# Far keys gathered as fp32 rows and turned by a rank table, in a kernel of sparse attention and windowed layers

## The edit

The 512 latents and the softplus of the rope channels, in both orders of the halves, are kept as 96 fp32 rows a token, so that one fp32 product with an fp32 one-hot gathers both parts of a key. VectorE multiplies the gathered unit by a table of cosines and sines by rank as it takes it out of PSUM, for all sixteen units; the table of turned keys in the bridge, its products and its splits are gone. A unit is now 32 tokens x 32 ranks rather than 8 ranks x 128 tokens. Each token has one score product, of 96 x 32 keys against its eight queries and an identity that brings the values along; GpSimd places the queries. The diagonal reductions become one copy. The queries stay in fp32 and are moved within the chip's SBUF by eighteen transfers in the bridge; the loads of split queries in the attention are gone. For the far half of a unit's one-hots, the last tile is skipped where it cannot be picked.

```diff
-                    for w in range(NW_T):
-                        at = i * P + WIN * w
-                        last = mm(k.Wb[:, (NW_T * i + w) * 32:(NW_T * i + w + 1) * 32], k.xnT[:, at:at + P],
-                                  W("dkv4", 0, CKV), start=True, stop=True)
+                    mm(k.Wb[:, 96 * i:96 * i + 96].rearrange("p (a d) -> p a d", d=32),
+                       k.xnT[:, i * P + WIN:i * P + WIN + P], k.gather_w, start=True, stop=True)
+                for i in range(TILES):
+                    last = mm(k.Wb[:, 96 * TILES + 32 * i:96 * TILES + 32 * i + 32], k.xnT[:, i * P:i * P + P],
+                              W("dkv4", 0, CKV), start=True, stop=True)
...
             def keep_indices(i):
-                link(ve.tensor_copy(idx_f[:, :], idx_u[:, :]))
                 if i == 0:
+                    link(ve.tensor_copy(idx_f[:, :], idx_u[:, :]))
                     link(ve.tensor_tensor(idx_f[:, :], idx_f[:, :], C("keep0"), ALU.mult))
-                    link(ve.tensor_tensor(idx_f[:, :], idx_f[:, :], C("fill0"), ALU.add))
-                link(ve.transpose(idx_t[:, :], idx_f[:, :]))
-                ins = ve.tensor_copy(k.idx_h[:, i, :], idx_t[:, :])
+                    ins = ve.tensor_tensor(k.idx_h[:, i, :], idx_f[:, :], C("fill0"), ALU.add)
+                else:
+                    ins = ve.tensor_copy(k.idx_h[:, i, :], idx_u[:, :])
                 if i < TILES - 1:
                     ins.then_inc(a.far_idx_kept, 1)
...
             def keep_windows():
                 dve.wait_ge(rW.full, rW.nth("ckvs"))
-                ve.tensor_copy(k.ckvS[:, :, :, :], k.Wb[:, 0:TILES * NW_T * 32].rearrange("p (i w d) -> p i w d", w=NW_T, d=32)
-            def value_rest():
+                ve.tensor_copy(k.GW[:, :], k.Wb).then_inc(a.ckvs_ready, 1)
+
+            def gathered_softplus():
-                dve.wait_ge(a.value_mid, 1)
-                ve.tensor_tensor(k.CX[:, :, 64:96], vrest[:, :, :], k.CX[:, :, 32:64], ALU.subtract).then_inc(a.value_lo, 1)
+                dve.wait_ge(a.gk_log, 1)
+                ve.scalar_tensor_tensor(k.G[:, :, 0:64], k.G[:, :, 0:64], 0.0, gk_tmp, ALU.max,
+                                        ALU.add).then_inc(a.gk_soft, 1)
 
...
-            def turn(m):
-                bank, r, split = rank_bank(m)
-                e = m % 2
-                r.start(pe, rank_job(m, 0), split, 3 * (m // 2) + 3)
-                mm(bank, k.soft_kr[32:64, 0, tile(m // 2)], k.rot_tab[:, e * 512:(e + 1) * 512],
-                   start=True, stop=True, skip_group_check=True).then_inc(r.full, 1)
-
-            def take_off(m, q):
-
-                bank, r, split = rank_bank(m)
-                pe.wait_ge(split, 3 * (m // 2) + q + 1)
-                r.more(rank_job(m, q + 1))
-                mm(bank.rearrange("p (r d) -> p r d", d=32), C("neg_bf").bitcast(BF), rank_dst(m, q),
-                   start=False, stop=True, skip_group_check=True).then_inc(r.full, 1)
-
...
+            def move_rope(c):
+                sp.wait_ge(a.qa_ready, c + 1)
+                for hh in range(GR):
+                    for row in (0, 32):
+                        sp.dma_start(k.QS[row:row + 32, GR * c + hh, :], qa[32 * hh:32 * hh + 32, c, :]).then_inc(a.q_moved, 16)
+
+            def move_content():
+                sp.wait_ge(a.content_kept, 2)
+                for par in range(2):
+                    sp.dma_start(k.QS[64:96, :, :].rearrange("p (a b) t -> p b a t", b=2)[:, par, :, :],
+                                 k.q_loc[32 * par:32 * par + 32, :, :]).then_inc(a.q_moved, 16)
+
+            move_rope(0)
+            move_content()
...
-            def gather_content(n):
-
-                i = n // QTR
+            def gather(n):
+
+                i = n // OCT
+                reg, r = gathered(n)
                 pe.wait_ge(a.onehot_ready, n + 1)
-                rZ.start(pe, f"gc{n}", a.kc_ready, n + 1)
+                r.start(pe, f"g{n}", *copied(n))
                 for e in range(2):
-                    for j in range(i + 1):
-                        last = mm(k.Z[0:96, e, :], k.CX[:, j, :], onehot[:, n % 2, j, e * 512:(e + 1) * 512],
-                                  start=(j == 0), stop=(j == i))
-                last.then_inc(rZ.full, 1)
-
-            def gather_rope(n):
-
-                i, q = n // QTR, n % QTR
-                rY.start(pe, f"gr{n}", a.kr_far_ready, n + 1)
-                for r in range(RB):
-                    for j in range(i + 1):
-                        last = mm(k.Y[0:96, r // 4, (r % 4) * P:(r % 4 + 1) * P], k.XR[:, j, q * RB + r, :],
-                                  onehot[:, n % 2, j, r * P:(r + 1) * P], start=(j == 0), stop=(j == i))
-                last.then_inc(rY.full, 1)
+                    tiles = range(i + 1) if e or not i else range(i)
+                    for j in tiles:
+                        last = mm(reg[0:96, e, :], k.G[:, j, :], onehot[:, n % 2, j, e * 512:(e + 1) * 512],
+                                  start=(j == 0), stop=(j == tiles[-1]))
+                last.then_inc(r.full, 1)
 
...
-            def far_scores(i, o):
-
-                reg, r = quad_region(i, o)
-                r.start(pe, f"fs{i}.{o}", a.far_ready, OCT * i + o + 1)
-                if i == 0 and o == 0:
-                    pe.wait_ge(a.stack_ready, 1)
-                if o == 0:
-                    pe.wait_ge(a.kc_ready, QTR * (i + 1))
-                    pe.wait_ge(a.kr_far_ready, QTR * (i + 1))
-                    pe.wait_ge(a.q3_loaded0, 96 * (i + 1))
-                if o == OCT // 2:
-                    pe.wait_ge(a.q3_loaded1, 96 * (i + 1))
-                for q in range(8):
-                    t, out = 8 * o + q, reg[:, q // 4, (q % 4) * P:(q % 4 + 1) * P]
-                    mm(out, KC[:, i % 2, t, :], q3c[:, :, GR * t:GR * t + GR], start=True, stop=False)
-                    last = mm(out[:, 0:96], KR[:, i % 2, t, :], q3r[:, :, GR * t:GR * t + GR], start=False, stop=True)
+            def far_scores(n):
+
+                reg, r = far_bank(n)
+                keys, ready = keys_of(n)
+                r.start(pe, f"fs{n}", a.far_ready, n + 1)
+                pe.wait_ge(*ready)
+                pe.wait_ge(a.q_ready, n + 1)
+                for u in range(8):
+                    for g in range(GR):
+                        t = 8 * g + u
+                        last = mm(reg[32 * g:32 * g + 32, u, :], keys[:, t, :], QX[:, n % OCT, t, :], start=True, stop=True)
                 last.then_inc(r.full, 1)
 
...
+            def place_queries(n):
+
+                i, o = n // OCT, n % OCT
+                far_read(pool, n - OCT)
+                picked = k.QS[:, :, tile(i)].rearrange("p h (g o u) -> p g u h o", g=GR, u=8)[:, :, :, :, o]
+                nc.gpsimd.tensor_copy(QX[:, n % OCT, :, 0:HEADS].rearrange("p (g u) h -> p g u h", g=GR), picked).then_inc(a.q_ready, 1)
...
             def one_hots(n):
-                i = n // QTR
+                i = n // OCT
+                reg, r = gathered(n)
                 dve.wait_ge(loads[n % 2], 16 * (n // 2 + 1))
                 if n >= 2:
-                    dve.wait_ge(a.kr_far_ready, n - 1)
+                    dve.wait_ge(r.full, r.nth(f"g{n - 2}"))
                 for j in range(i + 1):
-                    last = ve.tensor_scalar(onehot[:, n % 2, j, :], idxb[n % 2], C("iota")[:, j:j + 1], None, ALU.is_equal)
+                    cols = slice(512, 1024) if i and j == i else slice(0, 1024)
+                    last = ve.tensor_scalar(onehot[:, n % 2, j, cols], idxb[n % 2][:, cols], C("iota")[:, j:j + 1], None,
+                                            ALU.is_equal)
                 last.then_inc(a.onehot_ready, 1)
 
-            def keep_rope(n):
-                i, q = n // QTR, n % QTR
-                dve.wait_ge(rY.full, rY.nth(f"gr{n}"))
-                if n:
-                    dve.wait_ge(a.kr_far_ready, n)
-                ve.tensor_copy(KR[:, i % 2, :, :].rearrange("p t (g r) -> p t g r", g=GR)[:, :, :, q * RB:(q + 1) * RB],
-                               k.Y[0:96, :, :].rearrange("p a (r g t) -> p t g (a r)", g=GR, t=32)).then_inc(a.kr_far_ready, 1)
+            def keep_keys(n):
+                reg, r = gathered(n)
+                keys, _ = keys_of(n)
+                dve.wait_ge(r.full, r.nth(f"g{n}"))
+                far_read(dve, n - OCT)
+                ve.tensor_tensor(keys, reg[0:96, :, :].rearrange("p a (t r) -> p (a t) r", r=FAR),
+                                 k.rank_tab.unsqueeze(1).broadcast_to([96, UT, FAR]), ALU.mult).then_inc(a.keys_kept, 1)
 
...
-            def take_scores(i, o):
-
-                reg, r = quad_region(i, o)
-                dve.wait_ge(r.full, r.nth(f"fs{i}.{o}"))
-                dve.wait_ge(a.vfar_ready, OCT * i + o + 1)
-                for g in range(GR):
-                    part = reg[32 * g:32 * g + 32, :, :].rearrange("p a (q c) -> p (a q) c", c=P)[:, :, 0:96]
```

(248 more changed lines are left out.)

438 lines of the change are left out of this document (101 added, 337 removed).

## The program it belongs to

```python
c_kv = x @ W_dkv                                             # 32 wide
_, idx = jax.lax.top_k(I, kk)                                # kk = 96
key_c = (c_kv @ W_uk)[bi, idx].reshape(B_, L_, kk, N_HEAD, D_HEAD)
value = (c_kv @ W_uv)[bi, idx].reshape(B_, L_, kk, N_HEAD, D_HEAD)
...
kr_sel = (x @ W_kr)[bi, idx]
angles_k = jnp.arange(kk, dtype=jnp.float32)[:, None] * theta[None, :] + delta
key_r = _pope(kr_sel, angles_k[None, None, :, :])            # softplus, then the turn by rank
...
scores = (jnp.einsum('bhld,bhlkd->bhlk', q_c, k_c) + jnp.einsum('bhld,blkd->bhlk', q_r, key_r)) * scale
attn = jax.nn.softmax(scores.astype(jnp.float32), axis=-1).astype(v.dtype)
```

## Baseline

| what | value |
|---|---|
| time, median of 3 (lowest to highest) | 1181.49 us (1178.93 to 1184.9) |
| profiled execution, its span | 1184.1 us |
| TensorE busy | 965.1 us, 81% |
| VectorE busy | 802.6 us, 68% |
| ScalarE busy | 657.0 us, 55% |
| GpSimd busy | 269.7 us, 23% |
| one-hot, 128x1024 f16 to bf16, mean of each half | 628 and 484 ns |
| copy out of a rope unit on VectorE, 96x1024 | 1217 ns |
| reduction of scores on VectorE, four to a group of 8 x 4 tokens | 355 ns each |
| index loads, 256 KB each, issue to landing | 3.7 and 4.5 us |

### One profiled run, no edit

One profiled execution on the slowest core, in us unless ns is written; L12 is line 12 of the kernel. 1 busy time (PEld: TensorE's weight loads), 2 busy tenths in 40 slices (PEclk: granted clock), 3 DMA queues, 4 the chain that ended last, 5 costly groups with the idle time before them and its releaser, 6 DMA issues. The chain is left out here.

```text
span 1184.1 us, 23070 instructions
## 1 busy us (share of the span) xinstructions
PE 965.1 (81%) x8624; PEld 563.3 (48%) x8624; DVE 802.6 (68%) x1627; ACT 657.0 (55%) x1676; POOL 269.7 (23%) x198
## 2 busy tenths in 40 slices
PE   3788979688688987878769897978976889796895
PEld 2253452467335344356633534436762353534673
DVE  3645879498453697859827289786973539885985
ACT  1365557466436565747544656565663654674674
POOL 0322640000042372000103247000102307500000
PEclk9999989899689999889979998898978999987997
DMA  8010000774001010167301001037620100016650
GB/s 295 1 32 9 19 21 33 126 125 72 9 9 25 9 24 20 53 131 124 47 8 28 6 10 24 20 93 126 110 26 7 32 1 19 16 32 141 116 82 8
DMA packets 236477, 61.91 MB, mean 52 GB/s; under 512 B 221152, under 2 KB 231904, under 8 KB 236000
## 3 DMA queue, kind: packets, MB, share of 16 engines
q1 hardware_dynamic: 236352, 60.28, 25.2%
HBM read 45.45 MB, written 7.47 MB: 45 GB/s over the span
## 5 line engine op out<-in xcount | busy, mean ns | idle before, releaser
L2037 DVE TENSOR_REDUCE xnT<-PS 32x64 f32<-32x192 f32 x256 | 90.8, 355 | 35.8 <-ACT V L1914 32.6
L1663 PE MATMUL PS<-onehot,CX 128*96 128x512 bf16 x320 | 87.5, 407 | 32.4 <-DVE onehot L2012 28.5
L1898 ACT ACTIVATE KC<-PS 96x1024 bf16<-96x1024 f32 x64 | 65.0, 1016 | 59.0 <-PE PS L1663 58.9
L800 ACT ACTIVATE S<-PS,nmax 128x128 f32<-128x128 f32 x256 | 89.9, 396 | 13.1 <-DVE nmax L1036 13.1
L1883 POOL TENSOR_TENSOR SC<-SC,jrec 128x1280 f32<-128x1280 f32 x12 | 28.9, 2409 | 289.9 <-DVE jrec L2069 289.9
L1673 PE MATMUL PS<-onehot,XR 128*96 128x128 bf16 x1280 | 86.9, 225 | 1.1 <-DVE KR L2020 1.0
L1673 PEld LDWEIGHTS PS<-onehot,XR 128*96 128x96 bf16 x1280 | 80.6, 128 | 10.6 <-DVE KR L2020 7.4
L788 ACT ACTIVATE sq<-PS 128x512 f32<-128x512 f32 x64 | 38.1, 595 | 81.1 <-PE PS L448 60.5
L715 POOL TENSOR_TENSOR S<-S,rrec 128x1024 f32<-128x1024 f32 x32 | 60.7, 1896 | 78.3 <-DVE rrec L1041 78.2
L1701 PE MATMUL PS<-q3c,KC 96*128 96x128 bf16 x512 | 62.8, 227 | 14.7 <-DVE xnT L2037 11.7
L447 PE MATMUL PS<-hT,wts 128*128 128x512 f32 x128 | 70.3, 632 | 5.1 <-ACT hT L778 4.0
(11 more groups left out here) (246 smaller groups left out, 2278.2 us busy)
## 6 DMA issues: line engine op xcount, KB each, us to landing
q3c<-q_scratch SPq DMA_DIRECT2D x96, 96.0 KB, 3.3
q3r<-q_scratch SPq DMA_DIRECT2D x96, 96.0 KB, 3.7
idxb<-idx_scratch SPq DMA_DIRECT2D x32, 256.0 KB, 3.7
xn<-idx_scratch SPq DMA_DIRECT2D x32, 256.0 KB, 4.5
v<-v SPq DMA_DIRECT2D x56, 128.0 KB, 2.3
q_scratch<-q3s SPq DMA_DIRECT2D x16, 384.0 KB, 2.8
consts<-consts_dram SPq DMA_DIRECT2D x1, 2691.5 KB, 9.0
wts<-weights_dram SPq DMA_DIRECT2D x1, 2560.0 KB, 20.0
```

The source lines that it names most:

```text
L800: last = op(S[:, i, h, :], reg[:, h // 4, (h % 4) * P:(h % 4 + 1) * P], ACT.Exp, bias=nmax[:, i, h:h + 1], accum_out=rsum[:, i, h:h + 1])
L1663: last = mm(k.Z[0:96, e, :], k.CX[:, j, :], onehot[:, n % 2, j, e * 512:(e + 1) * 512], start=(j == 0), stop=(j == i))
L1898: op(KC[:, i % 2, :, :].rearrange("p t (g r) -> p t g r", g=GR)[:, :, :, q * RB:(q + 1) * RB], k.Z[0:96, :, :].rearrange("p a (r g t) -> p ...
L2037: last = ve.tensor_reduce(SN[32 * g:32 * g + 32, :, 8 * o:8 * o + 8].rearrange("p h t -> p t h"), part, AX.X, ALU.add)
```

## A guess before measuring

TensorE was taken to carry the attention stage. Attention +15, bridge -10 and 2 us saved elsewhere sum to +3 us a sequence, 12 us in all: 1193 us, range 1160 to 1226, with chance 0.52 of slower.

## Measured

Run time went up by 5.0%.

| | before | after |
|---|---|---|
| time, median | 1182.58 us | 1243.48 us |
| ratio, 95% interval | | 1.0504 (1.046 to 1.0548) |
| span of the profiled execution | 1184.1 us | 1238.0 us |
| TensorE busy | 965.1 us | 999.3 us |
| VectorE busy | 802.6 us | 727.6 us |

The change makes the kernel 5% slower. Two engines lose much work and the time still rises, so the stretches have to be read. First the same stretches of the first sequence, in the kernel after: the bridge, the attention up to its tail, the tail.

What follows compares the result with a forecast made beforehand.

Steps and rivals of the forecast that it cites:

- TensorE gets 18 us more work in the attention: Attention, each sequence: fp32 gather and score products replace four groups of bf16 products, giving TensorE 18 us more to do.
- The new products: Attention, per sequence: 68 fp32 products of 512 columns at 1.1 us, 75 us, plus 512 score products, 18 us.
- The old products: Attention: four groups of bf16 products taken out, 298.8 us busy in all, or 75 us a sequence.
- Some 8 of 16.7 us of idle time go with the loads of split queries: Attention: of TensorE's 16.7 us idle, some 8 should go with the loads of the split queries.
- One-hots behind key products cost 5 us: Attention's last tile: one-hots behind the key product of the unit ahead cost TensorE another 5 us.
- The bridge gets 10 us shorter: Bridge: without the table, queries, feed-forward and ten transfers remain, 27 us in place of 37.
- 2 us elsewhere: Storing of the picks and last take-out of scores: both shorter, giving 2 us more a sequence.
- The strongest way to the other side: Attention: fp32 work fills the idle 16.7 us, one-hot waits don't show, growth 6 us or less; ends near 1158 us.

## Afterwards

### Why the prediction was wrong

The direction was right and the size was not: 1193 us forecast, 1243 us measured, outside the range of 1160 to 1226. The step that failed is the price of VectorE's order: that one-hots stand behind a key product was put at 5 us a sequence, and it cost 12.6 us in the first sequence.

The main cause of the miss, and of most of the loss, is VectorE's list in the last tile. From unit 12 on, the change puts the one-hots of a unit behind the key product of the unit ahead. VectorE takes its list in order; the key product waits for its gather, so the one-hots start only when that gather ends, and TensorE has nothing to gather meanwhile. With the four pairs swapped back and nothing else touched the kernel took 1194.0 us, a ratio of 1.014 in place of 1.050. The Trainium skill, page "TensorE: Matmul & The Clock Gate", section "Architectural detail: the array is 16× 32×32, not 1× 128×128", says that VectorE is strict FIFO; the trace agrees, with a one-hot that starts at 258.70 us, behind a key product that waited 4.00 us.

The attentions of all four sequences, each with its tail, show the same (the sums of the stretches in the kernel before, as changed, and with the pairs swapped, the last on another chip):

```profile
sum 453.10, PE 347.50 PEld 264.74 DVE 312.88 ACT 250.73 POOL 36.84; mean PE 86.87 PEld 66.19 DVE 78.22 ACT 62.68 POOL 9.21
```

```profile
sum 552.30, PE 429.92 PEld 223.51 DVE 312.26 ACT 156.75 POOL 94.92; mean PE 107.48 PEld 55.88 DVE 78.06 ACT 39.19 POOL 23.73
```

```profile
sum 505.50, PE 414.88 PEld 219.04 DVE 324.00 ACT 156.52 POOL 101.66; mean PE 103.72 PEld 54.76 DVE 81.00 ACT 39.13 POOL 25.42
```

They grew by 99.2 us where the forecast had 60 (15 a sequence), and the swap alone takes back 46.8 of them, where the forecast had 20 for the order (5 a sequence). All else together came to 731.0 us before and 685.7 us after the change: 45.3 us less, where the forecast had 48.

The terms of the prediction, one by one, for one sequence:

- *TensorE gets 18 us more work in the attention.* The difference came out near by luck: with the order put right TensorE was busy 89.9 us up to the tail of the first sequence, against 70.8 us in the kernel before, 19.1 us more, but both sides of the difference were priced too high. The new products were put at 93 us and kept TensorE busy 79 us (262.3 and 53.9 us for all four sequences): an fp32 product of 512 columns follows the next in 0.86 us, not in the 1.1 us of two records' busy times, and the new score products took 13.5 us, not 18. The old products were put at 75 us and come to some 56: adding the busy times of two score lines that alternate counts their overlap twice. 62.8 and 61.6 us were listed for 1024 score products, but these start 0.05 us apart, which makes 51 us for all. Their timeline in the kernel before (start, length) shows each begun long before the last has ended:

```profile
261.58 0.22 PE L1701 MATMUL PS<-q3c,KC 96*128 96x128 bf16 x1
261.64 0.20 PE L1702 MATMUL PS<-q3r,KR 96*128 96x96 bf16 x1
261.68 0.22 PE L1701 MATMUL PS<-q3c,KC 96*128 96x128 bf16 x1
...
262.33 0.20 PE L1702 MATMUL PS<-q3r,KR 96*128 96x96 bf16 x1
```

- *Some 8 of 16.7 us of idle time go with the loads of split queries.* TensorE idled 9.1 us with the order put right, 7.6 less. In the kernel as changed it idled 17.8: the gain was there and was given back to the one-hots. Most of it can be seen in the first sequence of the kernel before: SyncE issues twelve query loads ahead of the next index load, VectorE waits 7.30 us for that load to make its one-hots, and TensorE 6.02 us for the one-hots:

```profile
212.11 4.07 SPq L1830 DMA_DIRECT2D q3c<-q_scratch  x3
...
220.92 1.72 SPq L1830 DMA_DIRECT2D q3r<-q_scratch  x3
222.68 0.67 SPq L1838 DMA_DIRECT2D idxb<-idx_scratch  x1
```

```profile
227.67 0.88 DVE L2012 TENSOR_SCALAR onehot<-idxb,consts 128x1024 bf16<-128x1024 f16 x2 [7.30 <-DMA idxb<-idx_scratch]
```

```profile
228.61 1.94 PE L1663 MATMUL PS<-onehot,CX 128*96 128x512 bf16 x4 [6.02 <-DVE onehot L2012]
```

- *One-hots behind key products cost 5 us.* This is the step that failed. The mechanism was named, but its size was 12.6 us: the stretch went from 111.6 to 99.0 us when the pairs were swapped. I had counted the wait of the gather alone (8.3 us of waits for one-hots, 2.3 after the swap). The take-out of scores stands behind the same one-hots and held up TensorE's transposes (4.6 us of waits, 2.2 after the swap), and the last gather ran in part at a lower clock (7.95 us, 6.17 after the swap).
- *The bridge gets 10 us shorter.* It went from 37.0 to 29.5 us, 7.5: right in kind, 2.5 us too much. The prediction counted ten transfers in it, and the list has eighteen.
- *2 us elsewhere.* The first stage went from 136.7 to 132.5 us and the attention's tail from 28.0 to 25.7, so 6.5 us, more than forecast.

The strongest way to the other side held that the fp32 work fills the idle time and the one-hot waits don't show, so that the attention grows by 6 us or less. With most of those waits gone it still grew by 11.5 us (87.5 to 99.0), and the kernel was 1.4% slower than before.

What is left then is the gather's work on TensorE. With three bf16 passes in place of an fp32 product (two of them over zeros), and the order right, the kernel took 1173.2 us, a ratio of 0.9955. The two causes add: 3.6% of the time of the kernel before for the order and 1.9% for the passes. The order is not the only handle, either: with the order of the change and the gather cut to a single bf16 pass, at a coarser output, the kernel took 1144.5 us, a ratio of 0.975. The Trainium skill, page "FP8 and Floating Point Precision", section "TensorE Precision Notes", says that a true fp32 product is four passes through the array. The trace agrees: 0.86 us from one such product to the next, 0.225 us for a bf16 pass of the same shape, a factor of 3.8.

VectorE's sixteen key products were not the limit: they cost 19.5 us a sequence (77.9 us in all), but VectorE's whole work in the stretch rose from 64.9 to 66.9 us only, since the reductions left. Its place in the order was what cost.

### What to carry to other kernels

When an operation with a long wait is put into an engine's list, look at what stands behind it: whatever feeds the next round belongs ahead of it, and the cost is the chain that closes (product, take-out, next input, next product) and whatever else stands behind it in the list, not the instruction's own time. Price pipelined products by the distance between their starts, since busy times of interleaved lines overlap. And idle time that a change frees is a gain only if no new wait takes it: say which wait ends last in the new lists before booking it.

### What the runs showed of the hardware

On the whole the clock granted to TensorE in the attention was lower where TensorE had less to do. Over the attention of the first sequence up to its tail it was 0.97 of 2.4 GHz with the one-hots ahead, 0.91 with three bf16 passes in place of an fp32 product beside that, and 0.81 with one pass in the order of the change; the changed kernel itself showed 0.95 in one execution and 0.92 in another. So work taken from TensorE was partly paid back in clock: by the spacing of the products three passes take 12.6 us off, and its busy time fell by 7.5; one pass takes 43 us off, and it fell by 37.3.

In the kernel as changed the last gather began behind a wait of 2.32 us and ran at 0.78, for a while at the lower level of 1.2 GHz (0.50), and took 7.95 us. In the kernel with the one-hots ahead it ran at 1.00 and took 6.17. A wait alone does not settle it, though: behind the wait of 3.28 us in the same kernel the clock stayed at 1.00. In the kernel as changed, the stretch with the longer wait and the gather behind it; then the stretch ahead of the last gather, that gather, and its slow part:

```profile
267.40:271.50 4.10, 0.82 (x66) 0.72 (x65) 4.00 (x7) 0.38 (x1) 0.61 (x1) 1.00 0.01 4
272.38:278.50 6.12, 6.12 (x19) 2.14 (x17) 0.83 (x3) 1.02 (x1) 0.00 (x0) 1.00 0.17 50
...
289.70:293.50 3.80, 1.48 (x69) 1.20 (x68) 3.65 (x6) 0.38 (x1) 0.00 (x0) 1.00 0.00 0
293.50:301.40 7.90, 7.90 (x18) 2.71 (x18) 0.28 (x2) 0.00 (x0) 0.00 (x0) 0.78 0.00 0
295.00:297.00 2.00, 2.00 (x4) 0.69 (x3) 0.00 (x0) 0.00 (x0) 0.00 (x0) 0.50 0.00 0
```

The stretch that holds the same last gather with the one-hots ahead:

```profile
283.00:290.00 7.00, 7.00 (x64) 2.97 (x53) 1.28 (x4) 0.38 (x1) 0.00 (x0) 1.00 0.00 0
```

A one-hot of VectorE takes 0.75 us alone (the first of the sequence, at 198.13 us) and took 3.38 us where GpSimd was copying and zeroing (kernel after; VectorE's third one-hot and GpSimd's list beside it):

```profile
204.44 3.38 DVE L1796 TENSOR_SCALAR onehot<-idxb,consts 128x1024 f32<-128x1024 f16 x1
```

```profile
202.79 3.59 POOL L1674 COPY QX<-consts 96x4096 f32<-96x4096 f32 x1 [43.97 <-issue]
206.33 0.95 POOL L1676 MEMSET PB<- 128x1024 f32 x1
```

It ended at 207.82, 0.54 us after GpSimd's zeroing, and with the copy moved to ScalarE it took 1.16 us. The Trainium skill, page "SBUF — State Buffer", section "SBUF: two separate sides", describes a pair of ports that VectorE in its faster modes and GpSimd share, as a lock held for a whole instruction; the trace agrees as far as these two times go, but no run here shows in which mode the one-hot runs.
